# A two-layer graph network: t and the weighings taken graph by graph, one low half on GpSimd, wv's on VectorE, new banks, and the fourth pair ahead of the third

### Which function is being tuned?

```python
# x (64,128,256), adj (64,128,128), nodemask (64,128); all float32
h = relu(layernorm(x))
h = relu(adj @ (h @ W1) + b1)          # L0, three graph convolutions
h = relu(adj @ (h @ W2) + b2)
x = x + adj @ (h @ W3) + b3
h = relu(layernorm(x))                 # L1
q, k = split(h @ Wqk); v = h @ Wv
agg = adj @ (k * mask)
w = mask * sum(q * agg, -1) / 16
x = x + softmax(w, over the nodes)[..., None] * v
```

### What was edited?

The product t of pair 2, the last one, is made graph by graph, as `tg:4` and `tg:5` in two banks, each with its own semaphore count. `weigh` takes a graph instead of a pair, and the eight weighings have a new order. `turn_w` moves from behind `v:4` and `v:3` to behind `v:4`, and `turn_p` from behind `v:0` and `v:1` to behind `v:3` and `v:0`. The low half of the masked h of pair 3 moves from VectorE (one fused step per graph) to GpSimd (a multiplication and a subtraction); wv's low half moves from GpSimd to VectorE. The rounding of o1 is done in two halves for pair 1 as well as pair 0. Loads and first statistics take pair 3 before pair 2, and on GpSimd two additions of b3 change places with their neighbours.

```diff
--- before.py
+++ after.py
@@ -25,8 +25,10 @@
 EPS = 1e-5
 BANKS = 8
 EARLY_PAIRS = 1
-BY_CHUNK = {"o1": (0,), "o2": ()}
+BY_CHUNK = {"o1": (0, 1), "o2": ()}
+T_BY_GRAPH = (2,)
 UNSCALED = (0, 1)
+MASKED_ON_POOL = (3,)
 CENTERED_ON_DVE = (1,)
 WEIGHTS = ("w1", "w2", "w3", "wv")
 SOFTMAX = ((0, 1, 2, 3),)
@@ -40,12 +42,12 @@
 graph:4 pair:1 graph:5 pair:0 graph:6 graph:7
 """
 SP_ORDER = """
-x:0 x:1 first:0 adj:1 weight:w1 weight:w2 x:2 adj:2 weight:w3 x:3 adj:3 qk:0 qk:1 b3:0 weight:wv
+x:0 x:1 first:0 adj:1 weight:w1 weight:w2 x:3 adj:3 weight:w3 x:2 adj:2 qk:0 qk:1 b3:0 weight:wv
 """
 PE_ORDER = """
 warm:12 zT:0/0 zT:1/1 o1:0/2 o1:1/3 s2:0/4 s2:1/5 o2:0/6 zT:3/7 o2:1/0 o1:3/1 zT:2/2 s3:0/3 s2:3/4 x1:0/5 o1:2/7
 o2:3/6 s3:1/1 s2:2/3 x1:1/0 s3:3/2 o2:2/4 m:0/5 h2T:0/7 x1:3/6 agg:0/1 m:1 s3:2/3 h2T:1/0 agg:1/4 x1:2/2 h2T:3/6 t:0/7
-t:1/3 t:3/5 h2T:2/1 agg:3/2 agg:2/4 t:2/0 v:4/6 v:3/3 turn_w:0/2 v:0/1 v:1/4 turn_p:0/7 v:2/5 v:5/0 v:6/2 v:7/7
+t:1/3 t:3/5 h2T:2/1 agg:3/2 agg:2/4 tg:4/0 tg:5/6 v:4/3 turn_w:0/2 v:3/7 v:0/1 turn_p:0/2 v:1/4 v:2/5 v:5/0 v:6/6 v:7/2
 """
 ACT_ORDER = """
 center:0 zT_hi:0 zT_hi:1 o1:0 o1:1 s2:0 h:3 s2:1 zT_hi:3 o2:0 h:2 o1:3 zT_hi:2 s3_hi:0 o2:1 qk_hi:0 s2:3 o1:2 o2:3
@@ -53,16 +55,16 @@
 agg:1 h2T_hi:3 h2:2 h2m_hi:2 h2T_hi:2 agg:3 agg:2 exp:0 p_col:0 scale_v:0
 """
 DVE_ORDER = """
-stats1:0 aggr1:0 minus_mean:0 stats1:1 aggr1:1 scale_aT:0 center:1 scale_aT:1 w_hi:w1 w_lo:w1 zT_lo:0 w_hi:w2 zT_lo:1 stats1:2 o1_hi:0 o1_lo:0
-stats1:3 o1_hi:1 aggr1:3 aggr1:2 o1_lo:1 shift1:3 aT_hi:0 w_hi:w3 w_hi:wv shift1:2 zT_lo:3 aT_hi:1 o2_hi:0 o1_hi:3
+stats1:0 aggr1:0 minus_mean:0 stats1:1 aggr1:1 scale_aT:0 center:1 scale_aT:1 w_hi:w1 w_lo:w1 zT_lo:0 w_hi:w2 zT_lo:1 stats1:3 aggr1:3 o1_hi:0 o1_lo:0
+o1_hi:1 o1_lo:1 shift1:3 stats1:2 aggr1:2 aT_hi:0 w_hi:w3 shift1:2 zT_lo:3 aT_hi:1 o2_hi:0 w_hi:wv w_lo:wv o1_hi:3
 o1_lo:3 s3_lo:0 zT_lo:2 o2_hi:1 x1:0 stats2:0 aT_hi:3 aggr2:0 o1_hi:2 o2_hi:3 o1_lo:2 s3_lo:1 shift2:0 x1:1 stats2:1
 aggr2:1 aT_hi:2 h2m_lo:0 s3_lo:3 shift2:1 o2_hi:2 x1:3 stats2:3 aggr2:3 h2m_lo:1 h2T_lo:0 shift2:3 s3_lo:2 m_lo:0 x1:2
-stats2:2 aggr2:2 h2T_lo:1 shift2:2 h2T_lo:3 weigh:1 h2m_lo:3 h2m_lo:2 h2T_lo:2 weigh:0 weigh:3 weigh:2 least:0 p_row:0
+stats2:2 aggr2:2 h2T_lo:1 weigh:0 shift2:2 h2T_lo:3 weigh:2 weigh:3 weigh:1 h2m_lo:2 h2T_lo:2 weigh:6 weigh:7 weigh:4 weigh:5 least:0 p_row:0
 out:3 out:4 out:2 out:5 out:6 out:7
 """
 POOL_ORDER = """
-pow1:0 pow1:1 w_lo:w2 pow1:3 pow1:2 w_lo:w3 aT_lo:0 add_b3:1 o2_lo:0 aT_lo:1 add_b3:0 qk_lo:0 minus_mask:0 o2_lo:1
-pow2:0 o2_lo:3 aT_lo:3 add_b3:3 pow2:1 qk_lo:1 o2_lo:2 pow2:3 aT_lo:2 add_b3:2 w_lo:wv pow2:2 add_v:0
+pow1:0 pow1:1 w_lo:w2 pow1:3 pow1:2 w_lo:w3 aT_lo:0 o2_lo:0 add_b3:0 aT_lo:1 add_b3:1 qk_lo:0 minus_mask:0 o2_lo:1
+pow2:0 o2_lo:3 aT_lo:3 add_b3:3 pow2:1 qk_lo:1 o2_lo:2 pow2:3 aT_lo:2 add_b3:2 h2m:3 pow2:2 h2m_lo:3 add_v:0
 """
 
 
@@ -173,6 +175,9 @@
         def by_graph(product, p):
             return psum[:, bank[product, p], :].rearrange("p (g f) -> p g f", g=GB)
 
+        def ps_t(p, g):
+            return psum[:, bank["tg", GB * p + g], 0:F] if p in T_BY_GRAPH else by_graph("t", p)[:, g]
+
         def ps_v(n):
             return psum[:, bank["v", n], 0:F]
 
@@ -213,9 +218,10 @@
         s3_done, s3_hi_made, s3_lo_made = sem("s3_done"), sem("s3_hi_made"), sem("s3_lo_made")
         x1_done, x1_made = sem("x1_done"), sem("x1_made")
         h2m_hi_made, h2m_lo_made = sem("h2m_hi_made"), sem("h2m_lo_made")
+        h2m_made, h2m_lo_pooled = sem("h2m_made"), sem("h2m_lo_pooled")
         h2T_done, h2T_hi_made, h2T_lo_made = sem("h2T_done"), sem("h2T_hi_made"), sem("h2T_lo_made")
         agg_done, agg_made = sem("agg_done"), sem("agg_made")
-        t_done, v_done = sem("t_done"), sem("v_done")
+        t_done, tg_done, v_done = sem("t_done"), sem("tg_done"), sem("v_done")
         w_col_made, w_turned, w_least_made = sem("w_col_made"), sem("w_turned"), sem("w_least_made")
         e_made, e_inv_made, p_row_made = sem("e_made"), sem("e_inv_made"), sem("p_row_made")
         p_turned, p_col_made = sem("p_turned"), sem("p_col_made")
@@ -316,13 +322,22 @@
                 pool.wait_ge(o2_hi_made, C * on_dve["o2_hi", p])
                 pool.tensor_tensor(feat_lo[p][:], feat[p][:], feat_hi[p][:].bitcast(F32), ALU.subtract).then_inc(o2_lo_made, 1)
 
+            def h2m_whole(p):
+                pool.wait_ge(h2_made, GB * on_act["h2", p])
+                pool.tensor_tensor(s2[p][:], h[p][:], mask_col[:, GB * p:GB * (p + 1)].unsqueeze(2).broadcast_to([P, GB, F]), ALU.mult).then_inc(h2m_made, 1)
+
+            def h2m_low(p):
+                pool.wait_ge(h2m_hi_made, on_act["h2m_hi", p])
+                pool.wait_ge(h2m_made, on_pool["h2m", p])
+                pool.tensor_tensor(node_lo[p][:], s2[p][:], node_hi[p][:].bitcast(F32), ALU.subtract).then_inc(h2m_lo_pooled, 1)
+
             def add_v(p):
 
                 pool.wait_ge(v_scaled, p + 1)
                 pool.tensor_tensor(x_pair[p][:], x_pair[p][:], agg[p][:], ALU.add).then_inc(early_out_made, 1)
 
             step = {"minus_mask": negate_mask, "w_lo": weight_low, "qk_lo": qk_low, "pow1": lambda p: power(1, p), "pow2": lambda p: power(2, p),
-                    "add_b3": add_b3, "aT_lo": aT_low, "o2_lo": o2_low, "add_v": add_v}
+                    "add_b3": add_b3, "aT_lo": aT_low, "o2_lo": o2_low, "h2m": h2m_whole, "h2m_lo": h2m_low, "add_v": add_v}
             for name, at in steps_of(POOL_ORDER):
                 step[name](at)
 
@@ -529,18 +544,19 @@
                 dve.wait_ge(h2T_hi_made, on_act["h2T_hi", p])
                 nc.vector.tensor_tensor(feat_lo[p][:], by_chunk("h2T", p), feat_hi[p][:].bitcast(F32), ALU.subtract).then_inc(h2T_lo_made, 1)
 
-            def weigh(p):
-
-                if on_dve["weigh", p] == 1:
+            def weigh(n):
+
+                p, g = divmod(n, GB)
+                if on_dve["weigh", n] == 1:
                     dve.wait_ge(minus_mask_made, 1)
                 dve.wait_ge(agg_made, on_act["agg", p])
-                dve.wait_ge(t_done, on_pe["t", p])
+                if p in T_BY_GRAPH:
+                    dve.wait_ge(tg_done, on_pe["tg", n])
+                else:
+                    dve.wait_ge(t_done, on_pe["t", p])
                 q, first = place[p]
-                for g in range(GB):
-                    n = p * GB + g
-                    last = nc.vector.scalar_tensor_tensor(out=agg[p][:, g], in0=by_graph("t", p)[:, g], scalar=minus_mask[:, n:n + 1],
-                                                          in1=agg[p][:, g], op0=ALU.mult, op1=ALU.mult, accum_out=w_col[q][:, first + g:first + g + 1])
-                last.then_inc(w_col_made, 1)
+                nc.vector.scalar_tensor_tensor(out=agg[p][:, g], in0=ps_t(p, g), scalar=minus_mask[:, n:n + 1], in1=agg[p][:, g], op0=ALU.mult,
+                                               op1=ALU.mult, accum_out=w_col[q][:, first + g:first + g + 1]).then_inc(w_col_made, 1)
 
             def least(q):
                 dve.wait_ge(w_turned, q + 1)
@@ -576,7 +592,8 @@
 
             read = {"m": lambda p: (weight_lo_made["m"], 1), "zT": lambda p: (zT_lo_made, on_dve["zT_lo", p]), "o1": lambda p: (o1_made, C * on_act["o1", p]),
                     "s2": lambda p: (s2_made, on_act["s2", p]), "o2": lambda p: (o2_made, C * on_act["o2", p]), "s3": lambda p: (s3_lo_made, on_dve["s3_lo", p]),
-                    "x1": lambda p: (x1_made, on_dve["x1", p]), "h2T": lambda p: (h2T_lo_made, on_dve["h2T_lo", p]), "t": lambda p: (w_col_made, on_dve["weigh", p]),
+                    "x1": lambda p: (x1_made, on_dve["x1", p]), "h2T": lambda p: (h2T_lo_made, on_dve["h2T_lo", p]), "t": lambda p: (w_col_made, max(on_dve["weigh", GB * p + g] for g in range(GB))),
+                    "tg": lambda n: (w_col_made, on_dve["weigh", n]),
                     "agg": lambda p: (agg_made, on_act["agg", p]), "turn_w": lambda q: (e_made, q + 1),
                     "v": lambda n: (v_scaled, n // GB + 1) if n < GB * EARLY_PAIRS else (out_made[n], 1),
                     "turn_p": lambda q: (p_col_made, q + 1)}
@@ -726,7 +743,10 @@
                 pe.wait_ge(h2m_hi_made, on_act["h2m_hi", p])
                 take_bank("agg", p)
                 passes(by_adj("agg", p), ("high", "left"), first=True)
-                pe.wait_ge(h2m_lo_made, on_dve["h2m_lo", p])
+                if p in MASKED_ON_POOL:
+                    pe.wait_ge(h2m_lo_pooled, on_pool["h2m_lo", p])
+                else:
+                    pe.wait_ge(h2m_lo_made, on_dve["h2m_lo", p])
                 passes(by_adj("agg", p), ("right",), final=True).then_inc(agg_done, 1)
 
             def product_t(p):
@@ -739,6 +759,16 @@
                 pe.wait_ge(h2T_lo_made, on_dve["h2T_lo", p])
                 passes(terms, ("left",), final=True).then_inc(t_done, 1)
 
+            def product_t_graph(n):
+
+                p, g = divmod(n, GB)
+                pe.wait_ge(h2T_hi_made, on_act["h2T_hi", p])
```

(10 more changed lines are left out.)

### Where does the old version spend its time?

The page is one execution under the profiler, slowest core; times in us unless marked ns, Lnnn a source line. Parts: engine busy times, 40 slices in busy tenths (PEclk is TensorE's granted clock), DMA queues, the critical chain, the costliest instruction groups (busy, mean ns, idle before and its releaser), DMA issues.

```text
span 57.2 us, 1146 instructions; the slowest of 8 cores (56.1 to 57.2 us)
## 1 busy us (share of the span) xinstructions
PE 51.6 (90%) x395; PEld 47.4 (83%) x395; DVE 42.9 (75%) x132; ACT 32.6 (57%) x67; POOL 29.8 (52%) x34
## 2 busy tenths in 40 slices
PE   1999693999899999999999999999999999999900
PEld 0343583899899999999999999999999999989800
DVE  2048916999782859998785999999979999538630
ACT  4405143055467993964957997979978781036000
POOL 4004500270699969988999787699840000002600
PEclk9999999999999999999999999999999999999997
DMA  0694899996300000000000000000000000000694
GB/s 0 155 297 138 216 258 302 331 287 188 126 0 0 11 6 0 0 0 0 0 0 0 0 0 17 0 0 0 0 0 0 0 0 0 0 11 0 232 359 143
DMA packets 3029, 4.40 MB, mean 77 GB/s; under 512 B 336, under 2 KB 1488, under 8 KB 3024
## 3 DMA queue, kind: packets, MB, share of 16 engines
q1 hardware_dynamic: 3024, 4.33, 25.2%
HBM read 3.28 MB, written 1.05 MB: 76 GB/s over the span
## 4 chain that ended last, share of the span: by engine, by line
PE 70%; DMA 11%; DVE 10%; SPq 3%; issue 1%; DVEq 0%
PE psum L599 57%; DMA w_raw<-in_w 11%; PE psum L688 6%; PE psum L639 3%; PE psum L722 3%; DVE feat_lo L486 2%; DVE stats L443 2%; SPq L231 1%; DVE w_hi L427 1%; DVE feat_lo L499 1%; DVE w_lo L431 1%; DVE x_pair L562 1%; DVE feat_hi L492 1%; SPq L237 1%; SPq L234 1%
## 5 line engine op out<-in xcount | busy, mean ns | idle before, releaser
L298 POOL TENSOR_TENSOR rstd<-mv,minus_half 128x2 f32<-128x2 f32 x8 | 7.1, 894 | 7.9 <-DVE mv L452 7.9
L443 DVE BATCH_NORM_STATS2 stats<-x_pair 128x6 f32<-128x256 f32 x16 | 6.0, 417 | 2.5 <-DMA x_pair<-in_x 2.4
L335 ACT ACTIVATE h<-x_pair,shift,rstd 128x256 f32<-128x256 f32 x12 | 6.6, 596 | 1.9 <-DVE shift L459 1.9
L322 POOL TENSOR_TENSOR x_pair<-x_pair,agg 128x512 f32<-128x512 f32 x1 | 1.3, 1293 | 9.8 <-ACT agg L407 9.8
L317 POOL TENSOR_TENSOR feat_lo<-feat,feat_hi 128x512 fp32r<-128x512 f32 x4 | 5.4, 1355 | 1.0 <-DVE feat_hi L508 0.9
L361 ACT ACTIVATE feat<-psum,first 128x256 f32<-128x256 f32 x8 | 3.4, 470 | 4.4 <-PE psum L599 4.3
L611 PE MATMUL psum<-zeros 128*128 128x512 bf16 x12 | 4.7, 577 | 1.2 <-DVE zeros L419 1.2
L308 POOL TENSOR_TENSOR x_pair<-x_pair,b_all 128x512 f32<-128x512 f32 x4 | 5.6, 1411 | 0.0
L599 PE MATMUL psum<-w_hi,feat_hi 128*128 128x256 f32 x32 | 5.4, 291 | 0.2 <-DVE feat_hi L495 0.2
L599 PE MATMUL psum<-w_hi,feat_lo 128*128 128x256 f32 x32 | 5.3, 289 | 0.0
L599 PE MATMUL psum<-w_lo,feat_hi 128*128 128x256 f32 x32 | 5.1, 282 | 0.0
(11 more groups left out here) (97 smaller groups left out, 149.9 us busy)
## 6 DMA issues: line engine op xcount, KB each, us to landing
x_pair<-in_x SPq DMA_DIRECT2D x4, 256.0 KB, 5.1
w_raw<-in_w SPq DMA_DIRECT2D x3, 256.0 KB, 6.6
qk<-in_qkT SPq DMA_DIRECT2D x2, 256.0 KB, 7.5
out<-x_pair SPq DMA_DIRECT2D x4, 128.0 KB, 1.9
out<-x_pair SPq DMA_DIRECT2D x2, 256.0 KB, 2.2
aT<-in_adjT SPq DMA_DIRECT2D x3, 128.0 KB, 6.6
wv_raw<-in_wv SPq DMA_DIRECT2D x1, 256.0 KB, 7.4
first<-in_first SPq DMA_DIRECT2D x1, 134.0 KB, 4.3
```

Source lines behind the costliest of these rows:

```text
L298: pool.tensor_tensor(rstd[p][:], mv[p][:, :, 1], minus_half[:], ALU.pow).then_inc(rstd_made[layer], 1)
L335: nc.scalar.activation(dst[p][:, g], x_pair[p][:, g], ACT.Relu, bias=shift[p][:, g:g + 1], scale=rstd[p][:, g:g + 1]).then_inc(made, 1)
L443: last = nc.vector.bn_stats(stats[p][:, g, 0:6], x_pair[p][:, g, :])
```

### What were the times without the change?

| | |
|---|---|
| time, median of 3 | 58.62 us (58.43 to 58.79) |
| the profiled execution: time | 59.04 us |
| its span on the slowest core; of all cores | 57.2 us; 56.1 to 57.2 us |
| TensorE busy | 51.6 us (90%) |
| VectorE busy | 42.9 us (75%) |
| ScalarE busy | 32.6 us (57%) |
| GpSimd busy | 29.8 us (52%) |
| chain that ended last | TensorE 70%, DMA 11%, VectorE 10% |

### What was expected?

TensorE, hardly waiting from 14.56 us, was taken to end the kernel, so time moves only by its waits: 58.62 - 0.16 (pair 1's cast) + 0.1 (tail), about 58.55 us, range 58.15 to 58.95 us.

### Faster or slower?

The kernel now needs 1.1% more time.

The changed kernel takes 59.46 us against 58.62 us before. The ratio is 1.0112, with a 95% interval from 1.0057 to 1.0167. I had forecast 58.55 us, 58.15 to 58.95 us: the kernel became slower, and the time lies above the range.

The account below looks back on a forecast made before the run.

Parts of the forecast that it names:

- the strongest way to slower: wv's cast and subtraction on VectorE delay pair 3's o1 cast; product some 0.6 us late, 59.2 us; slower by over 1%: 0.10.
- pair 1's wait: TensorE's 0.16 us wait on pair 1's rounded o1 goes, as the product needs only the cast's first half: -0.16 us.
- pair 3's statistics in front of the first cast: The fourth pair's extra statistics, now ahead of the first cast on VectorE, have about 0.1 us to spare.
- The earlier turn of the weights: In the tail, the turn behind one v product waits for the last weighing, until about 48.84 us: +0.1 us.
- t by graph, the masked low half on GpSimd and the weighings: These act on VectorE, where the products have some 0.4 us of slack: counted 0.

### Why was the prediction wrong?

The forecast was 58.55 us, with a range from 58.15 to 58.95 us; the kernel took 59.46 us.

**What bounds the kernel.** I said that TensorE runs almost without waits to the end and that the change acts only through its waits. That was right. In the profiled executions it is 45.02 us from the first w1 product to the last output before and 45.88 us after; the 0.86 us between them are changes of TensorE's waits and restarts, and the times differ by 0.84 us.

**The main cause.** TensorE stood waiting for one cast on VectorE, that of pair 3's o1 to its high half, and the cast was late because it could not end before a GpSimd step that was already running; wv's cast and subtraction, which the change put ahead of it on VectorE, made that GpSimd step later. I left wv's two steps out of the sum, as if the gap of 0.73 us ahead of the cast and the 0.35 us behind it would hide them, and named them only as the strongest way to slower (0.6 us, 59.2 us). That is the step that failed, and it decided the outcome. TensorE waited 0.69 us for the cast on every core (0.68 on two), and lost 0.28 us more behind the wait: its first group of matmuls took 0.58 us instead of 0.48 us, and the low half, subtracted behind the late cast, came late too. With wv's steps put back off that path, the stretch from the first w1 product to the last output fell by 0.54 us of the 0.87 us by which the change had lengthened it; the time fell from a ratio of 1.0112 to 1.0080, a difference that lies within the two intervals. The same two steps moved alone in the kernel before cost 2.5% (60.34 us). The gap was idle time of VectorE, but GpSimd worked in it: wv's subtraction took 1.65 us there, where I had taken 0.92 us at the worst, and the cast behind it 1.50 us. (Two steps of 0.92 us, less the 0.73 and the 0.35 us, are 0.76 us by the plain sum, and not 0.6 us.)

**Why two steps of 1.1 us cost so much.** The cast took 1.50 us beside GpSimd's addition of b3, and ended 0.28 us behind it; a cast of the same size, with GpSimd idle, took 0.42 us. Without wv's steps the cast still took 1.43 us and ended 0.28 us behind the addition. wv's subtraction acted by stretching GpSimd's two steps from 1.28 and 1.30 us to 1.39 and 1.73 us, which is the 0.54 us. When GpSimd was made to wait for the cast, with wv's steps still in front of it, the cast took 0.41 us and TensorE's wait was gone. On VectorE, subtractions from PSUM went on at 0.68 us beside a GpSimd step of 1.74 us. The Trainium skill, SBUF — State Buffer, section "Who interferes with whom", states that VectorE's casts in a two-port mode, and its instructions with two SBUF inputs beside a GpSimd instruction that reads SBUF, contend with GpSimd for one port pair, and that "Whoever issues first gets the shared pair for the whole instruction". By that rule a cast ends only behind the GpSimd step that already runs when it starts, and the trace agrees (0.28 or 0.29 us behind it, in the kernel before, in the change and without wv's steps). I had the slow cast (0.92 us) in the rows and read it as a number, not as the end of a GpSimd step.

**What the overlap costs without wv's steps.** Putting wv's steps back did not bring the whole delay back. From the first o2 to the first x1 product, where this cast lies, it is 8.11 us before, 9.06 us after the change, 8.52 us with wv's steps off the path, and 7.93 us with GpSimd waiting for the cast. So 0.54 us of the change's 0.95 us go with wv's steps; the other 0.41 us stay as long as the cast waits out the addition of b3, which the change's own order of GpSimd's steps puts there. This part is read from the traces: the kernel without wv's steps and with the old order of the additions was not run. (On the one core on which the cast began before the addition it took 0.43 us, and the stretch was 8.16 us; that core then waited 0.39 us further on, for a low half that GpSimd made later.)

**What this does not settle.** The overlap explains the late cast, but its removal did not make the kernel faster. GpSimd's wait brought a new wait of 1.16 us on o2's low half; with one addition moved out of the way the total was 45.34 us, no better than wv's steps off the path (45.31 us), against 44.98 us before the change. An order of GpSimd and VectorE without any of these meetings was not found, so the price of wv's steps in such an order stays open.

**The cast of o1 in halves.** I counted -0.16 us for pair 1's wait. The wait went, with the slower group of matmuls behind it: the two s2 products at that place took 0.37 us less. But pair 3's statistics in front of the first cast, to which I had given about 0.1 us to spare, made the first s2 product 0.14 us later (3.48 us and not 3.34 us behind the first w1 product, on the slowest cores). Up to the first o2 product it was 0.22 us less on the slowest cores (6.65 to 6.43 us) and 0.17 us as medians of all cores. So the sum came close to my term partly by luck, as two errors offset each other. The gain was lost again at pair 3's cast.

**The earlier turn of the weights.** I counted +0.1 us, 0.23 us was measured from the first v product to the last output. The mechanism was right: the last weighing began at 48.41 us behind the last t product, and the turn came at 49.01 us, 0.15 us later than straight behind its v product, which takes 0.72 us. The size was low, because the v product behind this turn was held up as well: it began 0.12 us after the turn, and 0.03 us after it before the change. The second turn costs the same in both kernels. With the two turns back, beside wv's steps off the path, 0.23 us came back and the time was that of the kernel before (ratio 1.0019, 0.9981 to 1.0058).

**The whole account.** As medians of all cores, the 0.87 us are +0.95 us around the cast of pair 3's o1 (0.54 us of it wv's steps, 0.41 us the meeting with the addition of b3), +0.23 us in the tail, -0.17 us ahead of the first o2 product and -0.15 us between the first x1 and the first t product. I had not forecast the last one. It is the same 15.99 us instead of 16.14 us in the kernel before with wv's steps moved alone, so the rest of the change is not what won it. That the time comes back to the old one with wv's steps and the turns undone is a balance: the 0.41 us that stay are covered by these two gains to within 0.1 us.

**Slack for the rest.** I counted 0 for t by graph, the masked low half on GpSimd and the weighings. No wait of TensorE on any of them shows in the trace but the late turn, and from the first t product to the first v product it is 7.71 us before and after; none of the three was undone by itself. The new order of the b3 additions, which I did not price, is better than the old one beside wv's steps: with the old order in the changed kernel the time was 60.76 us and the stretch 0.84 us longer. It also puts an addition beside the cast of pair 3's o1, as said above.

### What carries over to other kernels?

Before a step is put into a gap of VectorE, look at what GpSimd runs in that gap: a cast from SBUF to SBUF ends only behind the GpSimd step that already runs when it starts, however short it is by itself (0.42 us alone, 1.50 us here). Where an engine that sets the end waits, price the slower matmuls behind the wait and the second operand too; the 0.69 us wait cost 0.97 us here. A kernel in which the profile lists no wait can still be late there: with wv's steps off the path the product began 0.30 us late, right behind the cast, and no wait was listed. When three engines are packed this tightly, time won in one place was given back at the next meeting (1.13 us won around the cast when GpSimd waited for it, 1.42 us lost in the stretch behind).

### What did the runs show of the hardware?

- A cast of 128 x 512 from SBUF to SBUF on VectorE took 0.41 to 0.43 us when no GpSimd step was running as it started, and 0.92, 0.95, 1.43 and 1.50 us when one was; each of these four ended 0.28 or 0.29 us behind that step. A cast of half the size took 0.25 to 0.28 us alone and up to 1.38 us, and ended 0.15 us behind the step.
- wv's cast, which began 0.16 us before a GpSimd step, took its 0.42 us.
- The slow-down goes both ways: GpSimd's addition took 1.30 us, and 1.73 to 1.81 us beside a subtraction of VectorE with both operands in SBUF.
- After a wait TensorE's first group of four 128x256 matmuls took 0.58 us instead of 0.48 us until the next group began, behind the wait of 0.69 us as behind that of 0.16 us; the mean granted clock was 1.000 on the core of the first and 0.993 on that of the second.
